# VectorE's dependent chains handed out in parts of one or two instructions, and new issue orders for all engines

### What is the reference?

```python
x = ln(x + L0_attn(x))     # A: 16 heads, softmax over a window of 7 positions
x = ln(x + L0_xattn(x))    # B: masked attention against ctx_1024
x = ln(x + L0_ffn(x))      # X: 8 experts, top-k positions by sigmoid, rotary attention in each
x = ln(x + L1_attn(x))     # C: attention in a block, scores times a decay mask
x = ln(x + L1_xattn(x))    # D, E: memory row by argmax, then 16-head attention
x = ln(x + L1_ffn(x))      # F: quantised matmul, depthwise conv of width 3, silu, quantised matmul
```

### What was edited?

Where VectorE's code waits for its own preceding instruction, a `yield` is put between the two, so that a part of another station may be emitted there. There are 38 such places in the code of one group: 6 in A, 1 in B, 11 in X, 1 in C, 2 in D, 5 in E (2 of them from one place in a loop) and 12 in F (4 of them in the convolution, once for each of its four pieces). No instruction and no wait is added or dropped. All six strings of `ORDER` are replaced, VectorE's by a longer one. Of a diff that repeats one edit, the core:

```diff
                 m = own.mark(dve.tensor_reduce(den1, e_head, X, ALU.add))
+                yield
                 dve.wait_ge(own.sem, m)
...
                 m = own.mark(dve.max(m8_x[0:R, 0:8], sig))
+                yield
                 dve.wait_ge(own.sem, m)
                 m = own.mark(dve.match_replace(r1, m8_x[0:R, 0:8], sig, -1.0))
+                yield
                 dve.wait_ge(own.sem, m)
...
-                for k in range(2):
-                    m = own.mark(dve.tensor_copy(rounded_e, parts[:, :, :, k]))
-                    dve.wait_ge(own.sem, m)
-                    last = dve.tensor_tensor(parts[:, :, :, k + 1], parts[:, :, :, k], rounded_e, ALU.subtract)
-                    if k == 0:
-                        m = own.mark(last)
-                        dve.wait_ge(own.sem, m)
+                m = own.mark(dve.tensor_copy(rounded_e, parts[:, :, :, 0]))
+                yield
+                dve.wait_ge(own.sem, m)
+                m = own.mark(dve.tensor_tensor(parts[:, :, :, 1], parts[:, :, :, 0], rounded_e, ALU.subtract))
+                yield
...
                         if k == 0:
                             m = own.mark(last)
+                            yield
                             dve.wait_ge(own.sem, m)
                     last.then_inc(f_conv, 1)
...
                     if 0 <= at - 1 < NJ:
-                        convolved(at - 1)
+                        yield from convolved(at - 1)
                         yield
```

A line from the middle of each VectorE string, before and after:

```diff
-        "AFCFEEXAEAFEAXFAXEFBAFFAAFFBXBFAFFFFXAECFFAAFACCAAXFAAAAEAAFAFAFEFCXAFCFEEXAEAFXEAFABFEXAFFAAFFXBBFFAFFF"
+        "AFXAXAFAFAFAFACECEFFAAACFCAXFAAFAFAEFEAAAAXAFFFFCCCEAFCFFFFFEXFXEXXXXXEXEXFAEAEXFEEFFBFBEFAAXFFABXAXAXFBF"
```

More of the change, by code:

```diff
@@ L65 @@
 ORDER = {
[L66 to L69, removed]
     "PE": (
[L71 to L80, removed]
@@ new lines @@
+        "AAAAASASSSSBBAAAABSABAABABBXXAASXBAAXAXBAXBAAXXBBXXXXBSXABXXAASXBAXAXBXABBXAXCACXXXCXCXCCXACACXCACXACXCA"
+        "EXBEBABEBXBEBAXCAECXECECXXCCXEXCEXECAXCECACXCAEBAFBFEXFBAXFABXEFBXEBAFCXACXECECXEXCXCXFECEXCFECEACACFCXA"
+        "EXFABFAFEBFXABXBXEXBFEBFAXCAECXCEXCXEXCCXFCEXECFCEXCAEACFCXAEBFAFEFBXFABXBXFEXABEBAXCAFXCECXCEXXCECXFECE"
+        "XCEFCEACACFCXAEXBAFEFBFAXFBXBXFEXABEBAXFACECXECCXEXCXFCXECEXCFEXCEACAFCXCAEBFAFEFXBXFBABXAFEXBEBAXFACXCE"
+        "CXECXECCXFEXCEXCFECEACACFCXAXEFABFEFBAFBXAXBXFEBXBECAFAXCXECEXCXXCECFXECEXCFECEACAXFCXCAEFAFBFEBXABXFBXA"
@@ L81 @@
+        "FEBXEBAXCFAXCECXECEXCCXFEXCEXCFECEACXACFCXAEAFBFEBXFABFXBXFEXABEBXAFCEXACECXCXEXCCXECXFCECEFXCAEACFCXAEB"
+        "FAFEFBXABXFBXAEBFXEBAXCFEACEXCCXEXCXCFXCXECFECEXCAEACFCXAEBFAFBXFEABXFBXFEXABEBXACXFACECEXCEXCXCXFEXECFC"
+        "XECEACAFCXCAEFAFBFEBXABXFBXFEABXEBAFXACEXCECCXEXCFCXEXCEXCFECEACXACFCXBEFBFEXFBXBXEFBEXFBEXCXFECEXCXCXXC"
+        "ECXFECEXFCECFCXCCFCEFCFEXCXFCEXEFXFCEXXECXXEFCXEFCEXCEXECFCCECCFEFFCFECEEFCECFECCECECEFEFCCEFEFFFEFEFEEF"
+        "EEFEEFEFFFFFFFFFF"
     ),
@@ L82 @@
     "DVE": (
-        "SAAAAAAASASSSAAAAAAAAAAAAAASSAAAAAABAASSABBAAAAAAAAAAAAAAXSAXSXAAAAASAAXBAXAAAAAAAAAXAAAAABBXSAXXXAAAAAX"
-        "BBAAXBXAAAAAAAACAAAAAXCACAAXCXCAAAAAXEEEEEABABXBAAXEAAAAACAAXAAAACCAAXEECAFCXEEAAAAEFXEFFEBAXFFABAFFXBFF"
-        "AFFFXAECFFAAFACCAFXAAAAAAEFAFFAAFEXCAFCFEEXAEAEFAXFAXEBFAFFAABFFXBFAFFFFXAECFFAAFACCAXAFAAAAEAAAAFFFFECX"
-        "AFCFEEXAEAFEAXFAXEFBAFFAAFFBXBFAFFFFXAECFFAAFACCAAXFAAAAEAAFAFAFEFCXAFCFEEXAEAFXEAFABFEXAFFAAFFXBBFFAFFF"
-        "XAECFFAAAFCCAXFAAAAAEAAAFAFFFEXCAFCFEEXAEAFXEFAAEFAFBFXAAFFXBBFFAFFFXAECFFAAAFCCAXAFAAAAEAAFAFAFFXECAFCF"
@@ L88 @@
[L88 to L92, removed]
@@ L93 @@
-        "CFEFCFFFEEFFEEEFFFFFFFFEFFFFFFFEFFFFFEFFFFFFFFFFFFFFFFFFFFFFF"
+        "SAAAAASAASSAASAAAAAASAAAAAAAAAAAAAASSAAAAABBAASABABAAAAAAAAAAAAAAXAXAXAAXAXXXXSXAXSAAAAASAAXXXXBAABAXAXA"
+        "ABAXABAAAAAAAAAAAAXASAXXXXXXXXXXAAAABBAXXXAXABBXAAXAAAAXAAAAAAAAAACCAAACXACAAXXXXXXXXXCCCXCAAAAEEEEEEEEA"
+        "BBXBAAXXXBAAAAAAXEAXEAAAAAXCCAAACACAAAAEAEXECCCACXFXFXFXFXEXFXFXEAAAXAEFXEFEFFEBEBEFFABFFAXAFXBXFXFFAFFA"
+        "XFAFXAFEAEAXCACAFAACAFCAAAAFAFAFEFEAAAFFAFFXECCCAFCFFFFFFEEXXXXAXAAXAXFXEXEXFEEFFEBAEBXFFAFFBXAXXBFFAAFF"
@@ new lines @@
+        "FAXFAXFFEAXECACFFAACFAACAFAFAAAFAFXEAAEAAAFCCFFFCEAFCFXFFXFXFXFXEXEXXAAXFEEFXAEEFFEBAEBFFXFFBAXAXAXBFFAF"
+        "AFXAXAFAFAFAFACECEFFAAACFCAXFAAFAFAEFEAAAAXAFFFFCCCEAFCFFFFFEXFXEXXXXXEXEXFAEAEXFEFFBFBEFAAXFFABXAXAXFBF"
+        "AFFFFAFXFAEAEXFFACACAXAFAAFCFCFAAAAAEAEFXAAAAFAFFFECCACFFXFCFXFXFXFXEXEXXXAAEXFEAFEAFFBEBEAEFFXFFAAXBXFX"
+        "BFAFFXAFFAXAFAAFAEAECCFXFAAFCACAFAAAFAFEFEAAAAFAFFFEXCCCAFFFCFFFFXXXEXEXAAXAXAAXFXEEXEFFFEBEBEFFBAXFFABF"
+        "XFXXFFAFFAFXAXAFAFAACXCEFEACFAAACAFFAAAEAFEFAAFAAFAFXEFCCCAFFFCFFXFFXEXEXXAXAXAXFXEEXEFAFFEBAEBEFFXBFFAA"
@@ new lines @@
+        "XFXXBFFFAXAXFAFAFAFAEAECXCAFFCAAFCAAFAAAAFEFEFXAAAAFAFFFCCCEAFCFXFXFXFXFXFXEEXAXAXEEFAEXEFXFFEBEABFFAFFB"
+        "XAXXABFFFFAAFFFXAXAFAAXEAECCAFFAACACAAAAAFAAFAFEFEFXAAFFFFCCCEAFCFXFFXFXFXFXEXEXXAAXFEEXEAFEFEAFBEBXFFAF"
+        "FAAXBXXBFFFFFAFAFXEAXFAEFACACAFACAAFCXFAAFFAFAAAAAXEEAAAFCFCFCFEAFCFXFXFXFXFXFEXEXXAXAAXFAEEFEFEFEBEBFFA"
+        "FFXXAXABXFBFFFAXAXFAFFAFAEAEACXCAFFCAAFACFAFAFAAFXEAEAAAAFAFFFECCCAFFFFCFFXFXEXEXAXAXXAXFXEEXFEFEFEXBEBA"
+        "FFAFFAAXXBFXBFAFFAXFFFXFAEAFFEACCAAFACAAFCFXAAAAFAFEAEXAAAAFAFFFCCCEAFCFXFFXFXFXFXEXEXXXXEEFEBEEEBFFFFXF"
@@ L94 @@
+        "FFXBXXFBFFFEEXXFFFFFFCXCCFCXEEFFFFFFFFEFCFCCFFFFXFCXXXXXEEXXXFXEEEEEEFFFCFCFFFXFFXFFXFXFFFXXEFFCECFFFFXF"
+        "FFEFEFXECCCFCFFFFFEFEEEFEEEEFFFFFCCCFFEECFFFFFFFFFFEEFCCFFCFFEFFCFFEEFFFFFFFEEEFEEEFFFFFFFFFFEEFFFFFFFFF"
+        "EFEFFFFFFEFFFFFFFFFFFFFFFFFFFFFFFFFFFFFFFFFFF"
     ),
     "ACT": (
-        "AASAASASSSSSABAAABABABSABABBBXBXAAAAXAXAXBAXBABXXXXXBXABBXXBXAAASAXAXBXBXBXABCXABCXCXXCCXCXACCXCAXCAACAC"
-        "AXBXBBEBXBEEEEABCXAEBCXCEEEXECXCXEXCCCXCAEXCXECEAXAACFBAFBFABFXFBXFEFXBFFEEEAECFXFACBFEXCFXBXCEFCXEEECXE"
@@ L98 @@
[L98 to L107, removed]
+        "AAASSASASSBAAAABASBSASBBAABBBXXAAAAAXBAXBXAXABBXXXXXBBBXXBXAXAAABAXAXBXBXACAXXCXXBCXBCCXCAXCCXCXACAACAXC"
@@ new lines @@
+        "XBABBEBSXBEEEEAXCAEBCBCXEEXCCEXEXCEXCCCEXCAXXECEXACAABAFBFBFAXFFBFXEBFFXEEEEBACFFXFCAEFCXBXFCXECFXEEECXE"
+        "CCCEFCFFAXFECXAEXCAAFXFFABFFABBXFFXBEFXBFFEEEEAXCFABFCFEXCFXFBXCFCEXEEECXECCCXCEXAXFFFFECAEXFCAFABFAFFBB"
+        "XAFFXBEFXFBFEEEEAXCBFACFFXCEFXFXCXFCEEEECEXCCCBECXFAFFFECAECXXAAXFFFBFABFBXFFFXABEXFBFEEEEAXCFFFECFABFCX"
+        "BXFCXECXEEECEXCCCEXFCFAFFEXXECXACFAAFFAFBBFXBAFFXBFEFXBFEEEAXFCEFFACBXECBXFFXCEFCEEEXCEXCCCEFCFFAFEXCAEX"
+        "XACAXFFFABFBFABXFFBXEBFFXFEEEAECFXFFCAEFXCXBFXCFXCBEEEECEXCCCEFCFFAXFEXXECAXFCAAFFAFBBFBAXFFBXFEBFXFEEEE"
@@ new lines @@
+        "XACFFFACBXECBXFFCEXCFEEEXCEXCCCEXCXFAFFXFECAECXAAFFFABFBFBXAFFXBEFXFBFEEEEAXCFFFECABXCFXFBXCECXEEECXFCCE"
+        "CCEXFAFXFFXECAEXCFAAFFBAFBFBXAFFBXFBEFXFEEEEXCAFEFFCABFCXBFXCXCFXEECXEECCECXCEXAXFFFFECAEXCFAAFBFAFBFBXA"
+        "FFXBEFXFBFEEEEXACFFFACBEXCFBXFCXECFXEEEXCECCCXEFCFAFFEXXECAFXCAAFFAFBBFBXFFAXBEBFFXFEEEAEFXCEFFCABFFCXBX"
+        "FCEXCEEEXCEXCCCXECFFAFXFXECAEXCFBFFABFBXFXBEBFFEEEXEFFFEXFCBFFXCBEFXCFXEEXCECFXECXCCECFFFFECEXXFXCFCFCFC"
+        "CFXEFFFXEEFFXEECFFFXECFFXXFXCEEEECCEXCFXEFCFFEXCECXFCFFCFFCEFFEEEECECFFFCEEEFECCFFCEFFCFECFFCFFEEFFFFFEF"
@@ L108 @@
+        "FEEEEFFFEFFFEFEEFEFEEFFFFEEFFFFFFFFFFFFFFFFFFFFFF"
     ),
     "POOL": (
-        "ABABXABXCABCXEABCEXAFBCEXAFBCEXAFBCEXAFBCXEAFBCXEAFBCXEAFBCEXAFBCXEAFBCEXAFBCXEAFBCXEFCXEFCEFEFF"
+        "ABABXABXCABCXEABCXEAFBCXEAFBCXEAFBCXEAFBCEXAFBCXEAFBCXEAFBCXEAFBCXEAFBCXEAFBCXEAFBCXEFCEXFCEFEFF"
+    ),
+    "SP": (
+        "ASSSSAAABSSSBSSAAABAAAACABAAAACABBACAFAAABCBCFAAACFBAAAFAAACBFBCAAAFBAAACFCBAAAFBAAACFAAACCBFBAACCFFCFFF"
+        "F"
     ),
@@ L1185, in memory @@
                 dve.wait_ge(e_top, 4 * g + 4)
-                for k in range(2):
-                    m = own.mark(dve.tensor_copy(rounded_e, parts[:, :, :, k]))
-                    dve.wait_ge(own.sem, m)
-                    last = dve.tensor_tensor(parts[:, :, :, k + 1], parts[:, :, :, k], rounded_e, ALU.subtract)
-                    if k == 0:
-                        m = own.mark(last)
-                        dve.wait_ge(own.sem, m)
+                m = own.mark(dve.tensor_copy(rounded_e, parts[:, :, :, 0]))
+                yield
+                dve.wait_ge(own.sem, m)
+                m = own.mark(dve.tensor_tensor(parts[:, :, :, 1], parts[:, :, :, 0], rounded_e, ALU.subtract))
+                yield
+                dve.wait_ge(own.sem, m)
+                m = own.mark(dve.tensor_copy(rounded_e, parts[:, :, :, 1]))
+                yield
+                dve.wait_ge(own.sem, m)
+                last = dve.tensor_tensor(parts[:, :, :, 2], parts[:, :, :, 1], rounded_e, ALU.subtract)
                 last.then_inc(e_parts, 1)
```

### What does the profiler show before the change?

How to read it: one execution, slowest core, us unless ns; L and a number is a source line. 1 busy time by engine, 2 the same in 40 slices (tenths; PEclk the granted TensorE clock), 3 DMA queues, 4 the chain that set the end, 5 groups by cost and what they waited for, 6 DMA issues and landing times.

```text
span 1122.6 us, 19705 instructions
## 1 busy us (share of the span) xinstructions
PE 969.1 (86%) x7038; PEld 695.0 (62%) x7038; DVE 943.0 (84%) x2503; ACT 750.2 (67%) x1854; POOL 140.0 (12%) x401
## 2 busy tenths in 40 slices
PE   5768879999999999999999999989999888786552
PEld 3545657666767676767676676757576666564331
DVE  4799766689898989899999989898989886868854
ACT  2223454758696878778687868786868786767643
POOL 2000110101111020202020111111020201011000
PEclk8879899999999999999999999999999998999865
DMA  7832023011111212020303020211202000000000
GB/s 205 319 105 75 22 63 94 1 56 30 56 49 38 66 29 75 20 85 10 94 10 94 9 85 11 66 38 39 66 30 66 17 3 20 1 20 1 10 10 10
DMA packets 36626, 58.90 MB, mean 52 GB/s; under 512 B 6784, under 2 KB 15872, under 8 KB 36016
## 3 DMA queue, kind: packets, MB, share of 16 engines
q1 hardware_dynamic: 36528, 57.64, 16.7%
HBM read 28.65 MB, written 4.19 MB: 29 GB/s over the span
## 4 chain that ended last, share of the span: by engine, by line
DVE 52%; PE 31%; ACT 12%; issue 4%; POOL 1%; DMA 0%; SPq 0%; ACTq 0%; DVEq 0%; POOLq 0%
PE bank_c L444 9%; DVE area_f L1248 8%; PE bank_a L444 6%; PE banks_e L444 5%; DVE area_a L990 4%; DVE area_a L1034 4%; DVE neg_top L1181 4%; DVE area_f L1239 3%; DVE x L874 3%; DVE area_a L1038 3%; PE bank_f L444 2%; DVE area_f L1257 2%; PE bank_x L444 2%; ACT squares_out L1322 2%; DVE area_f L1263 2%
## 5 line engine op out<-in xcount | busy, mean ns | idle before, releaser
L1248 DVE SCALAR_TENSOR_TENSOR area_f<-area_f,w_convw 128x254 f32<-128x254 f32 x256 | 111.9, 479 | 10.3 <-ACT area_f L1548 7.8
L1548 ACT ACTIVATE area_f<-area_f,w_convb,w_convw 128x256 f32<-128x256 f32 x128 | 69.8, 594 | 29.1 <-DVE area_f L1239 28.7
L1310 ACT ACTIVATE area_bx<-bank_x 128x512 f32<-128x512 f32 (+1 forms) x144 | 70.0, 498 | 27.1 <-PE bank_x L638 15.6
L990 DVE TENSOR_TENSOR area_a<-area_a 128x512 f32<-128x512 f32 x112 | 73.0, 682 | 14.5 <-ACT area_a L1310 13.7
L1181 DVE TENSOR_REDUCE neg_top<-banks_e 128x8 f32<-128x1024 f32 x64 | 76.1, 1216 | 7.6 <-PE banks_e L444 7.3
L1310 ACT ACTIVATE area_a<-bank_a 128x512 f32<-128x512 f32 (+1 forms) x80 | 44.0, 550 | 49.1 <-PE bank_a L444 33.6
L1310 ACT ACTIVATE area_bx<-bank_c 128x512 f32<-128x512 f32 x64 | 34.5, 539 | 63.0 <-PE bank_c L444 59.9
L1034 DVE TENSOR_TENSOR area_a<-area_a 128x512 f32<-128x512 f32 x112 | 74.3, 684 | 0.4
L1519 ACT ACTIVATE area_e<-banks_e 128x512 f32<-128x512 f32 x128 | 68.6, 594 | 1.4 <-PE banks_e L795 1.4
L1038 DVE TENSOR_TENSOR area_a<-area_a 128x512 f32<-128x512 f32 x96 | 65.7, 684 | 0.3
L444 PE MATMUL bank_x<-area_bx 128*128 128x128 f32 (+1 forms) x256 | 54.8, 348 | 5.7 <-ACT area_bx L1454 4.2
(11 more groups left out here) (312 smaller groups left out, 2661.7 us busy)
## 6 DMA issues: line engine op xcount, KB each, us to landing
area_a<-area_a SPq DMA_DIRECT2D x96, 224.0 KB
area_a<-in_xT SPq DMA_DIRECT2D x16, 256.0 KB, 2.9
x<-in_x SPq DMA_DIRECT2D x16, 256.0 KB, 2.8
area_bx<-in_ctxT SPq DMA_DIRECT2D x16, 256.0 KB, 2.7
area_d<-in_ctxT SPq DMA_DIRECT2D x16, 256.0 KB, 2.6
y<-x SPq DMA_DIRECT2D x16, 256.0 KB, 2.2
w_wqkv_e<-in_wqkv_e SPq DMA_DIRECT2D x1, 3072.0 KB, 11.9
area_f<-in_raw SPq DMA_DIRECT2D x2, 1024.0 KB, 9.2
```

Source lines behind the costliest of these rows:

```text
L990: return dve.tensor_tensor(product_of(wi).rearrange("p (n t) -> p n t", t=P), qT0.rearrange("p c (b t) -> p (c b) t", t=P), kT0.rearrange( ...
L1248: last = dve.scalar_tensor_tensor(c4[:, i, :, dst], h4[:, i, :, src], cwt3[:, 2 * jj + i, k:k + 1], c4[:, i, :, dst], ALU.mult, ALU.add)
L1310: return act.activation(dst, src, ACT.Copy)
L1548: last = act.activation(c4[:, i], h4[:, i], ACT.Identity, bias=w["convb"][:, j:j + 1], scale=cwt3[:, j, 1:2])
```

### What were the times without the change?

| | value |
|---|---|
| median of 3 runs | 1125.49 us |
| span of the profiled execution | 1122.6 us |
| TensorE matmuls (PE) busy | 969.1 us (86%) |
| VectorE (DVE) busy | 943.0 us (84%) |
| ScalarE (ACT) busy | 750.2 us (67%) |
| GpSimd (POOL) busy | 140.0 us (12%) |
| chain that ended last | DVE 52%, PE 31%, ACT 12%, issue 4% |

### What did the forecast say?

The prediction took VectorE and TensorE to bound the kernel in turn. About 0.9 us a group over 16 groups is 14 us, with nothing for filling and emptying; 1125.5 - 14 gives 1111.5, forecast as 1112 us, range 1098 to 1125.

### Faster or slower?

New time over old: 0.975, so faster.

The change took the kernel to 1097.81 us (median of 4 runs, 1096.73 to 1099.08), against 1126.56 us for the kernel before in the same comparison. The ratio is 0.975, with an interval of 0.9732 to 0.9768: 28.8 us, or 2.5 per cent, less.

A forecast was written before the change was run, and what follows sets the result against it.

The forecast's parts named there:

- The price of a gap: In VectorE's queue, an instruction that depends on the one directly ahead was said to cost about 0.12 us.
- The share of filled places: Of VectorE's 38 places in a group, some 60% were taken as filled, about 2.7 us a group.
- TensorE as the ceiling: In the even stretch, TensorE's idle time, 2.8 us in 59.67, caps the gain per group while its work stays.
- the size of the gain per group: In the even stretch, the period was to fall by about 0.9 us, a third of TensorE's idle time.
- nothing was added for filling and emptying: At the kernel's start and end, chains were said to be bound by latency, which splitting doesn't shorten: no gain.
- The way to a slower kernel: Experts' ranking ends near 5 us later; if unhidden and TensorE idles 1 us more a group, about 1141 us; slower: 0.13.

### Why was the prediction right in direction and half the size?

**Forecast and result.** Forecast was a gain of about 14 us, to 1112 us with a range from 1098 to 1125 us. Measured were 28.8 us, twice that, and 1097.8 us, just under the lower end of the range.

**Main cause.** The kernel became 28.8 us faster (1126.6 to 1097.8 us), and a little over half of that, about 16 us, is VectorE's time in the gaps of its dependent chains. With the new orders kept instruction for instruction, but each filler made to wait for the chain step ahead of it, the kernel took 1114.0 us; as 157 more instructions stand in its profile, 16 us is rather an upper bound. The other 12 to 13 us come from divided chains and newly searched orders together, and weren't separated further. With the new orders but every chain whole, the kernel took 1164.3 us (chain at the place of its last part) or 1145.0 us (at that of its first): slower than before. So these orders give nothing without the divided chains. Orders searched anew for whole chains weren't tried, nor was one engine's old string beside the new ones.

**The price of a gap was right.** The prediction read 0.12 us from one dependent pair. With the gaps put back, two neighbouring starts moved apart from 0.30 to 0.41 us and from 0.33 to 0.46 us: 0.11 and 0.13. VectorE's busy time fell by 32.7 us in the change, and rose again by 28.6 us when each filler had to wait for the chain step ahead of it. The Trainium skill, "VectorE: DVE Perf Modes", section "The DRAIN you can't avoid", reports eight copies that took the same time with a semaphore after each as with one at the end. The trace of these reductions and products differs: a wait for the directly preceding instruction costs 0.11 to 0.13 us here, and the kernel's time follows it.

**The share of filled places was right.** 60 per cent was assumed, 390 of 608 (64 per cent) are filled.

**TensorE as the ceiling was right in kind.** TensorE's share of the chain went from 31 to 68 per cent. With constants in place of the values of four chains in the kernel after, so that 113 of its unfilled gaps went too, it took 1099.7 us, about the same; but VectorE's busy time fell by only 4.3 us there, so this says little. The ceiling was to hold "while TensorE's work stays as it is", and it nearly stayed: per group TensorE's idle time went from 2.8 to 1.6 us, and its busy time from 57.2 us (609.96 / 640 x 60.05) to 56.6 us (603.26 / 620 x 58.18). Over the whole kernel it fell from 969.1 to 964.1 us, 0.3 us a group; part of the 0.6 us may be which matmuls fall into the two stretches. Why the same matmuls are busy for less time stays open.

**The step that failed is the size of the gain per group.** The prediction took "about 0.9 us, a third of TensorE's idle time". It was 1.87 us (60.05 to 58.18): 1.25 us less idle time of TensorE, nearly half of it and not a third, and the rest as less busy time. The third had no row behind it. The sum priced the gaps and nothing else: with the new orders kept and every gap paid, a group takes 59.26 us, so the gaps give 1.08 us, near the 0.9 that was forecast, and the new orders with divided chains give another 0.79 us, for which the sum had no term.

**A second step failed: nothing was added for filling and emptying.** The reason given was that chains are bound by latency there, which splitting doesn't shorten. They gave 6.0 and 3.0 us of the 27.7 us between the spans. With the new orders kept and the gaps paid, filling takes 244.5 us to the reduction that is read (248.9 before the change, 242.9 after it), and emptying 273.3 us (273.2 and 270.2). So the gaps themselves are worth 1.6 us in filling and 3.1 us in emptying, and the new orders with divided chains 4.4 us in filling.

**The way to a slower kernel was a real one.** The prediction's rival was that a chain with fillers between its steps ends later. It does: the experts' ranking takes 3.6 us from the start of its first step to the end of its last in one group before (655.09 to 658.70) and 7.9 us in one after (634.29 to 642.19), 4.3 us more where near 5 was forecast. These are its first and last instruction, in the kernel before and after:

```profile
655.09 0.21 DVE L1070 TENSOR_SCALAR area_bx<-area_bx 64x128 f32<-64x128 f32 x1
...
658.42 0.28 DVE L1086 TENSOR_TENSOR area_bx<-area_bx 64x128 f32<-64x128 f32 x1
```

```profile
634.29 0.21 DVE L1083 TENSOR_SCALAR area_bx<-area_bx 64x128 f32<-64x128 f32 x1
...
641.91 0.28 DVE L1107 TENSOR_TENSOR area_bx<-area_bx 64x128 f32<-64x128 f32 x1
```

But TensorE waits for it 0.5 us in the whole kernel, not more than the 1.1 us before, so the orders leave the chain the time that it takes. Where they don't, the kernel gets slower: with the old orders and fillers put in on the spot, VectorE was busy for 21.6 us less and the kernel took 1167.1 us, 40 us more than before; of the 42.7 us between those two spans, 35.6 lie in filling and emptying.

### What carries over to other kernels?

- On an engine that executes in order, count the instructions that wait for the one directly ahead. Each costs the queue about 0.12 us here, most of which the profile counts as busy time, so that the share alone doesn't show it; an independent instruction between the two removes it. The kernel gained about a third of the queue time that this freed, while TensorE's share of the chain rose to 68 per cent.
- Divide the chains and search the orders in one step. Here the new orders with whole chains made the kernel slower by 1.3 and 3.3 per cent, and divided chains filled on the spot under the old orders by 3.5 per cent, while both together made it 2.5 per cent faster.
- When an engine has been made denser, look at the durations of those beside it. Under the old orders, taking 272 short waits off VectorE gained 9.5 us, and taking 48 more cost 22 us, since GpSimd had done its work beside them: TensorE's wait behind C's norm went from 1.3 to 18.8 us.

### What did the runs show of the hardware?

- A GpSimd power over 128x2 elements took 0.69 us in the median of its 16 times in the kernel before, and 3.61 us when it began just after the first of five VectorE products with both operands in SBUF. This agrees with the Trainium skill, "SBUF — State Buffer", section "Who interferes with whom": a VectorE instruction with two SBUF inputs and a GpSimd instruction that reads SBUF exclude each other. The trace adds that the hold lasted over five VectorE instructions in a row, not one. It doesn't always: in the kernel after, a power that began 0.22 us into such a product took 1.01 us and was through before the next one had ended. What decides between the two stays open.

```profile
443.29 1.01 POOL L1631 TENSOR_TENSOR bn_scale_c<-bn_scale_c,halves 128x2 f32<-128x2 f32 x1
```

```profile
443.07 0.68 DVE L1050 TENSOR_TENSOR area_a<-area_a 128x512 f32<-128x512 f32 x1
443.67 0.69 DVE L1046 TENSOR_TENSOR area_a<-area_a 128x512 f32<-128x512 f32 x1
```

- The kernel after seems to pay some of this as well: GpSimd's last three steps of C's norm take 1.88 us (483, 915 and 484 ns) instead of 1.24 us (244, 710 and 285 ns) in the mean, and GpSimd has 3 per cent of the chain instead of 1. What a shorter hold would bring wasn't tried.
